# One regular step for all batches, key sums ahead of the pooled rows, and an identity and two denominators held in PSUM

### What is the reference?

```python
x = x + x @ W0[cat] + b0[cat]                              # first layer
s = tanh(x @ W1 + b1) @ v                                  # one score per token
p = softmax(where(mask, s[None, :], -1e30))                # mask: prefix, suffix, or all but itself
x = x + (p @ x) / count                                    # pooled rows
x = x + x @ W2[subject].T + b2[subject]
z = relu(x @ Wd[prof] + bd[prof])
x = x + layernorm(x + z @ Wu[prof] + bu[prof]) * g[prof] + b[prof]
```

### What does the change do?

The lists of calls written out by hand are replaced on PE, DVE and ACT by one loop over steps, with every batch treated alike and the calls of a step in a new order. On PE the key sums of b-1 come ahead of the pooled rows of b-2, and a step ends with score rows, the first layer of batch b+2, and the transposed probabilities of b-1. On DVE the sum of score products moves behind both `normalise_probs`, and `x1` of batch b+2 stands between it and the maxima. On ACT the tanh comes ahead of `y_normalise`. The reciprocal row sums, the denominators and a copy of the identity are held in spare columns of PSUM banks. `nbmax_o` becomes two instructions with a per-partition scalar operand. The wait of DVE for the table of rows moves behind step 0. The index table is loaded first, x of batch 1 ahead of the first W2, and all but one of the indices are read from the copy in SBUF.

```diff
-        key_sums = ps_p[0][:, TB * (P + 1):TB * (P + 1) + TB]
+        c = TB * (P + 1)
+        key_sums, rsum, rdenom = (ps_p[0][:, c + TB * i:c + TB * (i + 1)] for i in range(3))
+        ident_ps = ps_p[1][:, c:c + P]
...
# SP
-            i0 = rows_of(ids, 0, 0, 2, w0.shape[0], SP_ENGINE)
-            load_w0(0, i0[0])
-            load_w0(1, i0[1])
+            first = sp.value_load(ids[0:1, 0:1], min_val=0, max_val=w0.shape[0] - 1)
+            load_w0(0, first)
             sp.wait_ge(ids_in, 16)
+            second = sp.value_load(ids_sb[0:1, 1:2], min_val=0, max_val=w0.shape[0] - 1)
+            load_w0(1, second)
...
# PE; key_sum_rows(b) waits for x3_fm of b-2, pool(b) as a whole for that of b-1
+            for b in range(LAST + 3):
+                A, B, C, D = b < BATCHES, 0 <= b - 1 < BATCHES, 0 <= b - 2 < BATCHES, 0 <= b - 3
+                if A: token_block(b, 0)
+                if D: adapter_up(b - 3)
+                if B: key_sum_rows(b - 1)
+                if C: pool(b - 2)
+                if A: token_block(b, 1)
+                if C: adapter_down(b - 2)
+                if C and b < LAST: x3_to_tm(b - 2)
+                if A: score_rows(b)
+                if b + 2 < BATCHES: l0(b + 2)
+                if B: transpose_probs(b - 1)
+                if C and b >= LAST: x3_to_tm(b - 2)
             adapter_up(LAST)
...
# DVE
-                nc.vector.tensor_tensor(nbmax_o[b][:, :], nbmax[b][:, :], mask_b[b][:, FLAG:FLAG + TB], ALU.add)
+                for j in range(TB):
+                    nc.vector.tensor_scalar(nbmax_o[b][:, j:j + 1], nbmax[b][:, j:j + 1], mask_b[b][:, FLAG + j:FLAG + j + 1], None, ALU.add)
...
-                nc.vector.tensor_tensor(rdenom[b][:, :], rsum[b][:, :], mask_b[b][:, RCOUNT:RCOUNT + TB], ALU.mult)
+                nc.vector.tensor_tensor(rdenom, rsum, mask_b[b][:, RCOUNT:RCOUNT + TB], ALU.mult)
...
-                nc.vector.tensor_tensor(wother_n[b][:, :], wother[b][:, :], rdenom[b][:, :], ALU.mult)
+                nc.vector.tensor_tensor(wother_n[b][:, :], rdenom, wother[b][:, :], ALU.mult)
...
-                nc.vector.scalar_tensor_tensor(prob_n[b][:, j, :], prob[b][:, j, :], rdenom[b][:, j:j + 1], ident[:, :],
+                nc.vector.scalar_tensor_tensor(prob_n[b][:, j, :], prob[b][:, j, :], rdenom[:, j:j + 1], ident_ps,
...
-            dve.wait_ge(rows_in, 16)
-            nc.vector.tensor_tensor(table[:, DIM:2 * DIM], table[:, DIM:2 * DIM], table[:, 2 * DIM:3 * DIM], ALU.subtract)
+            nc.vector.tensor_copy(ident_ps, ident[:, :])
...
+            for b in range(LAST + 3):
+                if D: y_stats(b - 3); y_mean_var(b - 3); y_var_eps(b - 3)
+                if C: x3_half(b - 2, 0); x3_half(b - 2, 1)
+                if B: row_sums(b - 1); row_sums_inverse(b - 1)
+                if D: y_shift(b - 3)
+                if B: row_denominators(b - 1); normalise_weights(b - 1)
+                if A: score_bias(b)
+                if B: normalise_probs(b - 1, 0); normalise_probs(b - 1, 1)
+                if C: bottleneck_bias(b - 2)
+                if A: score_sums(b, 0); score_sums(b, 1); x1(b + 2); block_maxima(b); row_maxima(b, 0); row_maxima(b, 1)
+                if b == 0: bias_rows()
...
# ACT: loads in the order ids, x(0), x(1), then wait for ids_in, w2(0), b1, v, w2(1), x(2), rows, w2(2)
+            for b in range(LAST + 3):
+                if C: own_rows(b - 2, 0); own_rows(b - 2, 1)
+                if A: score_tanh(b)
+                if D: y_normalise(b - 3)
+                if C: bottleneck_relu(b - 2)
+                if A: copy_v(b)
+                if B: copy_probs(b - 1)
+                if C: copy_x3(b - 2)
+                if A: key_exps(b); row_exps(b, 0); row_exps(b, 1); other_exps(b)
```

More of the change, by code:

```diff
@@ L94, in build @@
         rowsum = each("rowsum", [P, TB])
-        rsum = each("rsum", [P, TB])
-        rdenom = each("rdenom", [P, TB])
         wother_n = each("wother_n", [P, TB])
@@ L148, in build @@
         ident_ready = sem("ident_ready")
+        ident_ps_ready = sem("ident_ps_ready")
         counts_ready = sem("counts_ready")
@@ L234, in store @@
                 sp.dma_start(out[b, :, :, :], out_tm[b][:, :, :]).then_inc(stored[b % 3], 16)
-            i0 = rows_of(ids, 0, 0, 2, w0.shape[0], SP_ENGINE)
-            load_w0(0, i0[0])
-            load_w0(1, i0[1])
+            first = sp.value_load(ids[0:1, 0:1], min_val=0, max_val=w0.shape[0] - 1)
+            load_w0(0, first)
             sp.wait_ge(ids_in, 16)
+            second = sp.value_load(ids_sb[0:1, 1:2], min_val=0, max_val=w0.shape[0] - 1)
+            load_w0(1, second)
+            i0 = (first, second)
             i0 += rows_of(ids_sb, 0, 2, 5, w0.shape[0], SP_ENGINE)
@@ L288, in l0 @@
                 pe.wait_ge(w0_in[b], 16)
-                if b > 2:
+                if b > 1:
                     pe.wait_ge(x1_ready, all_of(b - 1, CH))
-                elif b == 2:
-                    pe.wait_ge(x1_ready, all_of(0, CH))
                 for m in range(CH):
@@ L319, in key_sum_rows @@
                 pe.wait_ge(ekey_ready, all_of(b))
-                if b > 0:
-                    pe.wait_ge(x3fm_ready, TB * CH * (b - 1) + TB)
+                if b > 1:
+                    pe.wait_ge(x3fm_ready, all_of(b - 2, TB * CH))
                 nc.tensor.matmul(key_sums, ones[:, :], prob_t[b][:, 0:TB, P], start=True, stop=True).then_inc(ksum_done, 1)
@@ L338, in pool @@
                 pe.wait_ge(rowsum_ready, all_of(b, TB))
+                if b > 0:
+                    pe.wait_ge(x3fm_ready, all_of(b - 1, TB * CH))
                 for m in range(CH):
-                    if m == 1 and b > 0:
-                        pe.wait_ge(x3fm_ready, all_of(b - 1, TB * CH))
                     for j in range(TB):
@@ L379, in _ @@
             l0(1)
[L380 to L419, removed]
-                    x3_to_tm(b - 2)
+            for b in range(LAST + 3):
+                A, B, C, D = b < BATCHES, 0 <= b - 1 < BATCHES, 0 <= b - 2 < BATCHES, 0 <= b - 3
+                if A:
+                    token_block(b, 0)
+                if D:
+                    adapter_up(b - 3)
+                if B:
+                    key_sum_rows(b - 1)
+                if C:
+                    pool(b - 2)
+                if A:
+                    token_block(b, 1)
+                if C:
+                    adapter_down(b - 2)
+                if C and b < LAST:
+                    x3_to_tm(b - 2)
+                if A:
+                    score_rows(b)
+                if b + 2 < BATCHES:
+                    l0(b + 2)
+                if B:
@@ L421, in _ @@
                     transpose_probs(b - 1)
-                    score_rows(b)
-                else:
-                    score_rows(b)
+                if C and b >= LAST:
                     x3_to_tm(b - 2)
[L426 to L434, removed]
@@ L435, in _ @@
-            adapter_down(LAST)
-            x3_to_tm(LAST)
             adapter_up(LAST)
@@ L461, in block_maxima @@
                 dve.wait_ge(nbmax_ready, all_of(b))
-                nc.vector.tensor_tensor(nbmax_o[b][:, :], nbmax[b][:, :], mask_b[b][:, FLAG:FLAG + TB], ALU.add).then_inc(nbmax_o_ready, 1)
+                for j in range(TB):
+                    nc.vector.tensor_scalar(nbmax_o[b][:, j:j + 1], nbmax[b][:, j:j + 1], mask_b[b][:, FLAG + j:FLAG + j + 1], None,
+                                            ALU.add).then_inc(nbmax_o_ready, 1)
             def row_maxima(b, j):
                 if j == 0:
-                    dve.wait_ge(nbmax_o_ready, all_of(b))
+                    dve.wait_ge(nbmax_o_ready, all_of(b, TB))
                 nc.vector.tensor_tensor_reduce(nmasked[b][:, j, :], scores[:, j * P:(j + 1) * P], mask_b[b][:, 0:P],
@@ L480, in row_sums_inverse @@
                 dve.wait_ge(rowsum_ready, all_of(b, TB))
-                nc.vector.reciprocal(rsum[b][:, :], rowsum[b][:, :]).then_inc(rsum_ready, 1)
+                nc.vector.reciprocal(rsum, rowsum[b][:, :]).then_inc(rsum_ready, 1)
             def row_denominators(b):
                 dve.wait_ge(rsum_ready, all_of(b))
-                nc.vector.tensor_tensor(rdenom[b][:, :], rsum[b][:, :], mask_b[b][:, RCOUNT:RCOUNT + TB], ALU.mult).then_inc(rdenom_ready, 1)
+                nc.vector.tensor_tensor(rdenom, rsum, mask_b[b][:, RCOUNT:RCOUNT + TB], ALU.mult).then_inc(rdenom_ready, 1)
             def normalise_weights(b):
                 dve.wait_ge(rdenom_ready, all_of(b))
-                nc.vector.tensor_tensor(wother_n[b][:, :], wother[b][:, :], rdenom[b][:, :], ALU.mult).then_inc(wothern_ready, 1)
+                nc.vector.tensor_tensor(wother_n[b][:, :], rdenom, wother[b][:, :], ALU.mult).then_inc(wothern_ready, 1)
             def normalise_probs(b, j):
-                nc.vector.scalar_tensor_tensor(prob_n[b][:, j, :], prob[b][:, j, :], rdenom[b][:, j:j + 1], ident[:, :],
```

(142 more changed lines are left out.)

### Where does the old version spend its time?

The page is one execution under the profiler, slowest core; times in us unless marked ns, Lnnn a source line. Parts: engine busy times, 40 slices in busy tenths (PEclk is TensorE's granted clock), DMA queues, the critical chain, the costliest instruction groups (busy, mean ns, idle before and its releaser), DMA issues.

```text
span 108.5 us, 1566 instructions
## 1 busy us (share of the span) xinstructions
PE 79.7 (73%) x364; PEld 61.1 (56%) x364; DVE 63.8 (59%) x253; ACT 45.3 (42%) x136; POOL 49.0 (45%) x103
## 2 busy tenths in 40 slices
PE   4983507999999998799979749838980977296600
PEld 4761305687788787587857538527850855183400
DVE  0000024047969499979897778795579556827081
ACT  0004000037465359364567637626561595216400
POOL 7113056510000761955863745585048146903970
PEclk9999985589999999999999999995899599859975
DMA  3285999898999920020020020002000200110022
GB/s 71 76 266 168 377 397 395 268 285 263 290 408 397 386 82 0 0 97 0 0 103 0 0 88 9 0 3 97 0 0 0 97 6 0 52 45 0 0 97 97
DMA packets 7386, 13.34 MB, mean 123 GB/s; under 512 B 1090, under 2 KB 1346, under 8 KB 7378
## 3 DMA queue, kind: packets, MB, share of 16 engines
q1 hardware_dynamic: 6208, 11.38, 29.7%
q10 hardware_dynamic: 1170, 1.86, 5.4%
HBM read 11.13 MB, written 2.11 MB: 122 GB/s over the span
## 4 chain that ended last, share of the span: by engine, by line
PE 49%; DVE 26%; DMA 7%; ACTq 6%; POOL 4%; issue 4%; ACT 1%; POOLq 1%; DVEq 1%
PE ps_v L306 18%; PE ps_y L370 7%; DVE prob_n L492 7%; DMA table<-rows_dram 7%; PE ps_sd L353 6%; PE ps_l L295 5%; PE ps_p L343 4%; DVE wother_n L489 4%; PE ps_t L332 3%; DVE rdenom L485 3%; ACTq L209 3%; DVE x_fm L498 3%; DVE stats L509 2%; PE ps_sd L315 2%; DVE rowsum L476 2%
## 5 line engine op out<-in xcount | busy, mean ns | idle before, releaser
L306 PE MATMUL ps_v<-wt_sb,x_fm 128*128 128x320 f32 x64 | 23.0, 492 | 4.5 <-DVE x_fm L444 4.5
L832 POOL TENSOR_TENSOR x3c<-x_tm,gc_sb 128x256 f32<-128x256 f32 x16 | 11.3, 729 | 19.4 <-ACT x_tm L690 19.4
L306 PEld LDWEIGHTS ps_v<-wt_sb,x_fm 128*128 128x128 f32 x64 | 12.7, 217 | 8.7 <-issue 6.4
L295 PE MATMUL ps_l<-x_fm,w_sb 128*128 128x256 f32 x56 | 14.1, 395 | 0.8 <-DMA w_sb<-w_dram 0.4
L841 POOL TENSOR_TENSOR scaled<-n_tm,gc_sb 128x256 f32<-128x256 f32 x14 | 9.9, 724 | 7.8 <-ACT n_tm L695 7.8
L509 DVE BATCH_NORM_STATS2 stats<-ps_y 128x6 f32<-128x256 f32 x16 | 6.1, 423 | 10.9 <-PE ps_y L370 10.9
L295 PEld LDWEIGHTS ps_l<-x_fm,w_sb 128*128 128x128 f32 x56 | 10.7, 199 | 2.8 <-issue 1.6
L836 POOL TENSOR_TENSOR rstd<-veps,half_neg 128x2 f32<-128x2 f32 x8 | 5.6, 702 | 14.7 <-DVE veps L518 14.7
L353 PE MATMUL ps_sd<-x_fm,wt_sb 128*128 128x257 f32 x32 | 9.0, 403 | 2.0 <-DVE x_fm L498 2.0
L370 PE MATMUL ps_y<-wt_sb,z_fm 128*128 128x256 f32 x32 | 9.8, 434 | 0.8 <-ACT x_tm L690 0.8
L847 POOL TENSOR_TENSOR out_tm<-scaled,x3c 128x256 f32<-128x256 f32 x14 | 9.9, 729 | 0.0
(11 more groups left out here) (63 smaller groups left out, 130.2 us busy)
## 6 DMA issues: line engine op xcount, KB each, us to landing
wt_sb<-w_dram SPq DMA_DIRECT2D x8, 257.5 KB, 7.3
w_sb<-w_dram SPq DMA_DIRECT2D x8, 257.0 KB, 5.8
gc_sb<-table_dram SPq DMA_DIRECT2D x8, 256.0 KB, 7.8
out_dram<-out_tm SPq DMA_DIRECT2D x7, 256.0 KB, 2.0
wt_sb<-w_dram SPq DMA_DIRECT2D x5, 321.0 KB, 6.1
x_fm<-xT_dram SPq DMA_DIRECT2D x5, 256.0 KB, 6.4
wt_sb<-w_dram ACTq DMA_DIRECT2D x3, 321.0 KB, 7.6
x_fm<-xT_dram ACTq DMA_DIRECT2D x3, 256.0 KB, 4.8
```

The source lines that it names most:

```text
L295: mm = nc.tensor.matmul(l0_bank[b][:, m * SEQ:(m + 1) * SEQ], w0_sb[b][:, k * DIM + m * P:k * DIM + (m + 1) * P], x0_fm[b][:, k, :], start ...
L306: mm = nc.tensor.matmul(ps_v[:, s * 512:s * 512 + V_COLS], x1_fm[b][:, k, s * P:(s + 1) * P], wt_sb[b][:, k * V_COLS:(k + 1) * V_COLS], st ...
L832: nc.gpsimd.tensor_tensor(x3c[b][:, s, :], x3_tm[b][:, s, :], gc_sb[b][:, DIM:2 * DIM], ALU.add).then_inc(x3c_ready, 1)
```

### How fast was the old version?

| what | before |
|---|---|
| median of three runs (lowest to highest) | 110.52 us (109.98 to 111.37) |
| profiled execution, time and span | 110.18 us, 108.5 us |
| PE, DVE, ACT, POOL busy | 79.7, 63.8, 45.3, 49.0 us |
| chain that ended last | PE 49%, DVE 26%, DMA 7%, issue of ACT 6% |
| pieces of it | `ps_v` L306 18%, `prob_n` L492 7%, table of rows 7%, `wother_n` L489 4%, `rdenom` L485 3% |
| first token blocks of batches 5, 6, 7 begin | 55.64, 64.84, 74.48 us |
| both token blocks of batch 1 (8 matmul instructions from 23.68 us) | 2.32 us |

### Faster or slower?

Change in run time: -5.7%.

The changed kernel takes 105.93 us in the median of four runs (104.08 to 107.42), against 110.94 us (109.98 to 111.38) for the kernel before: ratio 0.9426, with a 95% interval of 0.9292 to 0.9559. The profiled execution took 104.81 us with a span of 103.0 us, 5.5 us less than before.

What follows compares the result with a forecast made beforehand. The prediction took a loop of waits between engines as the bound. Batch 4 about 3 us earlier, steps 4 and 5 giving back 2, last two batches gaining 3 to 4, drain 2: 6 us less, 104.5 us, 8 in 10 between 101 and 108.5.

Steps and rivals of the forecast that it cites:

- 6 us from the start: At the kernel's start: token blocks begin near 11 us, not 16.83 us, once the wait for the table moves.
- up to 2.3 us from the clock: First eight token-block matmuls on PE: less idle ahead of them saves up to 2.3 us of half-clock time.
- batch 4 begins earlier by: Start and early steps: batch 4 begins about 3 us earlier, the start's gain partly given back by short early steps.
- step with a first layer, step without: Loop: about 10.3 us for steps 2 to 5 and 8.5 us for later ones, against 9.2 us before.
- steps 4 and 5 give back: Loop steps 4 and 5: they give back 2 us of the gain.
- batch 6 to the score rows of batch 7 gain: Last two batches: they gain 3 to 4 us.
- the drain gains: End of the kernel, after the last batches: the drain gains 2 us.
- the credit given to the PSUM operands: Denominator chain on DVE: short times with operands in PSUM, about 1.4 us less per step over three instructions.
- the first layer, in the chain between score rows and transposes: PE loop: each step with a first layer gets its 1.9 us in the chain, a cost.
- The layer norm behind the tanh: Score rows wait behind transposed x3 for ACT's norm; if steps with a first layer reach 12 us, contributes to about 114.

### Why the prediction came out right, and where its reasons did not

**The main cause is the new start, and it alone is worth all of the gain.** The times here are fast medians. Put on the kernel before with nothing else, it took the time from 108.70 us to 101.85 us (one run), a ratio of 0.937; the whole change has 0.943. With only the start put back, the changed kernel took 110.80 us (one run) against 104.45 us, no faster than the kernel before. In the new start DVE no longer waits until 15.5 us for a table that the first sums don't need. The token blocks begin at 10.75 us in place of 16.83 us. They also run at full clock, 2.32 us in place of 4.60 us: before, PE had stood idle for 4.47 us ahead of them and the granted clock was 0.5 to 0.8 in their slices. The prediction put them near 11 us, with 6 us from the start and up to 2.3 us from the clock; this term was right.

The new start has two parts, the moved wait for the table and the new order of loads, with x of batch 1 earlier, and no run takes them apart. In the kernel before, the first layer of batch 1 waited for its x:

```profile
10.36 1.99 PE L295 MATMUL ps_y<-x_fm,w_sb 128*128 128x256 f32 x8 [1.86 <-DMA x_fm<-xT_dram]
```

The same matmuls take 1.8 us until the token blocks in the changed kernel (8.95 to 10.75 us). So without the wait the blocks could have begun near 12.2 us: an estimate of 4.7 us for the wait and 1.4 us for the loads.

**The time came out right because the sum of the stages was right.** 104.5 us was predicted within 101 to 108.5, and 105.93 us measured. A batch begins with its first token block; in the two traces:

| stage | predicted | measured |
|---|---|---|
| batch 4 begins earlier by | 3 us | 46.55 - 44.30 = 2.25 us |
| step with a first layer, step without | 10.3, 8.5 us | 9.96, 8.23 us |
| steps 4 and 5 give back | 2 us | (64.22 - 44.30) - (64.84 - 46.55) = 1.63 us |
| batch 6 to the score rows of batch 7 gain | 3 to 4 us | (84.09 - 64.84) - (79.99 - 64.22) = 3.48 us |
| the drain gains | 2 us | 5.5 - 4.1 = 1.4 us |

The lines of the kernel before:

```profile
46.55 1.24 PE L306 MATMUL ps_v<-wt_sb,x_fm 128*128 128x320 f32 x4
...
74.48 2.34 PE L306 MATMUL ps_v<-wt_sb,x_fm 128*128 128x320 f32 x4
...
84.09 0.69 PE L315 MATMUL ps_sd<-ident,nscore 128*128 128x128 f32 x2 [3.12 <-DVE nscore L454]
```

And those of the changed kernel:

```profile
44.30 1.24 PE L308 MATMUL ps_v<-wt_sb,x_fm 128*128 128x320 f32 x4
...
64.22 1.24 PE L308 MATMUL ps_v<-wt_sb,x_fm 128*128 128x320 f32 x4
...
72.45 1.24 PE L308 MATMUL ps_v<-wt_sb,x_fm 128*128 128x320 f32 x4
...
79.99 0.41 PE L317 MATMUL ps_sd<-ident,nscore 128*128 128x128 f32 x2 [2.06 <-ACT z_fm L596]
```

In the last row, 5.5 us is the gain of the whole span and 4.1 us (84.09 - 79.99) what had been gained by then. Of the 3.48 us above it some 1.1 us are clock, which the prediction did not count there: the first token block of batch 7 took 2.34 us before and 1.24 us after.

**The step that failed is the credit given to the PSUM operands: about 1.4 us less per step.** The lengths were right, 0.16 us for the weights where it had been 0.65 us. The cause was not. With these operands back in SBUF and the new order kept, the weights took 0.161 us in the mean, a step without a first layer 8.22 us as against 8.23 us, and the kernel 102.71 us against 104.45 us in the fast medians, no slower. So the forecast of this step (8.5 us) held by luck: the order shortens it, and the operands add nothing. In these traces the DVE instructions with two SBUF operands are long beside large GpSimd instructions only, and the new order moves the chain into a gap between those, 49.51 to 50.60 us in the step read here. The prediction compared lengths with GpSimd running and standing still, but did not ask where GpSimd would be in the new order. The Trainium skill, page "SBUF — State Buffer", section "Who interferes with whom", says that DVE and GpSimd share a port pair and that a DVE instruction with two SBUF inputs contends with a GpSimd instruction that reads SBUF, while one with at most one such input, outside the 2-port modes, doesn't. The traces agree: 0.65 us with both in SBUF beside GpSimd, 0.16 us with one of them in PSUM beside GpSimd (in the old order with the new operands).

**What the prediction left out is what the order costs where it isn't needed.** It compared the change only with the kernel before. On the new start, the old order with PSUM operands takes 90.92 us, and the new order takes 104.45 us:

| start | operands | order | fast median |
|---|---|---|---|
| old | SBUF | old | 108.70 us |
| new | SBUF | old | 101.85 us (one run) |
| new | PSUM | old | 90.92 us |
| new | SBUF | new | 102.71 us |
| new | PSUM | new | 104.45 us (another set of runs; kernel before there 110.94 us) |
| old | PSUM | new | 110.80 us (one run) |

So the operands are worth some 11 us in the old order and nothing in the new one. The order costs 12 to 13.5 us with PSUM operands (the lower figure by the ratios to the kernel before, 0.943 against 0.834) and next to nothing without them. Both cure the same stretched chain, and the order pays for its cure.

**What the order pays with is the first layer, in the chain between score rows and transposes.** The prediction named this term, 1.9 us per step, and it was right: steps with a first layer are 1.73 us longer than the one without. Moving that one call ahead of the transposed x3, where PE stood idle for 1.60 us, took the step from 9.96 to 8.23 us and the kernel from 104.45 to 95.09 us in the fast medians. The layer norm behind the tanh, which the prediction also named, costs less: ahead of the tanh it gave a step of 9.42 us and 100.65 us. Between 95.09 us and the old order's 90.92 us, 3 to 4 us remain. In the two traces 2.8 us of it lie behind the start of batch 7 (31.4 against 28.6 us from there to the end of the span); what makes them was not taken apart.

### What carries over to other kernels?

Look first for a wait at the head of an engine's list for data that the first work doesn't use. Here its cost, with that of the later load of x, passed to the end in both orders of calls: the first token blocks begin 6.3 and 6.4 us earlier in the new start, and the kernel ends 6.4 and 6.9 us earlier. Two cures of one contention need not add: before crediting an operand move, look where the other engine's instructions will stand in the new order. When a call is independent of the loop's chain, as the first layer here, place it where its engine waits; its place alone was worth 9 us of 104.

### What was not expected of the hardware?

A DVE instruction of 0.16 us with two small SBUF operands (128 x 2) can take 0.65 us beside GpSimd. With the new start alone on the kernel before, the end of two such instructions lies within 0.03 us of the end of a GpSimd instruction: 54.23 against 54.21 us, 54.91 against about 54.88 us. There the length follows the GpSimd instruction of 0.70 us and not the size of the DVE instruction. Beside a GpSimd copy of 0.19 us, in the new order with the operands in SBUF, the same denominators took 0.16 us (48.27 us).

A fall of the clock went along with the stretched chain, but that the one causes the other is not shown. With the new start alone, the first token blocks of batches 6 and 7 took 2.34 and 2.17 us (granted clock 0.5 in the slices in which they begin), after PE had waited 1.17 and 0.87 us within a step for weights and probabilities; with PSUM operands in the same order it waited 0.64 and 0.32 us at most, and the first token blocks of batches 4 to 7 took 1.24 to 1.27 us. But in the kernel before, batch 6 came after the same two waits and ran at full clock:

```profile
63.08 0.41 PE L329 MATMUL ps_t<-ident,wother_n 128*128 128x128 f32 x2 [1.17 <-DVE wother_n L489]
...
64.84 1.27 PE L306 MATMUL ps_v<-wt_sb,x_fm 128*128 128x320 f32 x4
```
